# Row scan of a four-layer network: buffers of eight rows instead of four, work rows in another tensor

**Trace summary.** One profiled execution on the slowest core, in us unless ns is written; L12 is line 12 of the kernel. 1 busy time (PEld: TensorE's weight loads), 2 busy tenths in 40 slices (PEclk: granted clock), 3 DMA queues, 4 the chain that ended last, 5 costly groups with the idle time before them and its releaser, 6 DMA issues. The chain is left out here.

```text
span 8834.4 us, 200078 instructions
## 1 busy us (share of the span) xinstructions
PE 7381.1 (84%) x77472; PEld 3603.2 (41%) x77472; DVE 6421.9 (73%) x9298; ACT 5487.7 (62%) x6317; POOL 621.2 (7%) x279
## 2 busy tenths in 40 slices
PE   6987987986996897898798798699987778777877
PEld 2243243244244225325324334333334555555555
DVE  7977977986996897797797797677776545555454
ACT  6944963972991892793595496277775444444444
POOL 0000000000000000000000000155553000000000
PEclk9988988998997998898898898899999889888989
DMA  7827846854954972982883684477776423344442
GB/s 221 212 88 236 218 115 203 221 137 171 228 138 152 242 179 84 270 209 71 257 215 102 220 220 115 151 255 252 247 251 225 153 107 110 121 163 163 157 141 105
DMA packets 751644, 1574.26 MB, mean 178 GB/s; under 512 B 59280, under 2 KB 322704, under 8 KB 715920
## 3 DMA queue, kind: packets, MB, share of 16 engines
q1 hardware_dynamic: 750736, 1561.70, 58.8%
HBM read 1024.60 MB, written 536.87 MB: 177 GB/s over the span
## 5 line engine op out<-in xcount | busy, mean ns | idle before, releaser
L547 ACT ACTIVATE arena<-arena,spline_knots 128x2048 f32<-128x2048 f32 x1536 | 2971.1, 1997 | 191.3 <-DVE arena L507 190.9
L564 PE MATMUL ps<-arena,spline_weights 128*32 128x512 f32 x24576 | 2744.5, 595 | 24.4 <-ACT arena L547 24.4
L507 DVE TENSOR_SCALAR arena<-arena,spline_knots 128x2048 f32<-128x2048 f32 x1536 | 2059.2, 1342 | 250.0 <-PE ps L564 181.7
L564 PEld LDWEIGHTS ps<-arena,spline_weights 128*32 128x32 f32 x24576 | 747.2, 110 | 1940.5 <-issue 1603.4
L1114 PE MATMUL ps<-images,w_taps 128*128 128x512 f32 x2048 | 965.2, 620 | 147.9 <-ACT images L1057 87.5
L920 PE MATMUL ps<-images,wc_scaled 128*128 128x512 f32 x2048 | 975.5, 618 | 38.9 <-ACT arena L936 30.2
L1086 DVE SCALAR_TENSOR_TENSOR images<-ps,small,images 64x512 f32<-64x512 f32 x1024 | 768.0, 750 | 299.6 <-PE ps L1114 277.3
L656 DVE BATCH_NORM_STATS2 stats<-images 128x6 f32<-128x512 f32 x1024 | 615.8, 679 | 192.0 <-DMA images<-scanned 189.3
L679 PE MATMUL ps<-ident,images 128*128 128x128 f32 x4096 | 538.4, 287 | 200.3 <-DMA images<-scanned 151.2
L753 ACT ACTIVATE arena<-ps 128x512 f32<-128x512 f32 x1024 | 535.7, 603 | 271.7 <-PE ps L679 271.0
L1037 ACT ACTIVATE images<-images,row_shift,row_scale 128x256 f32<-128x256 f32 x1024 | 529.6, 594 | 256.8 <-DMA images<-mid 253.9
(11 more groups left out here) (115 smaller groups left out, 6991.6 us busy)
## 6 DMA issues: line engine op xcount, KB each, us to landing
arena<-turned_x SPq DMA_DIRECT2D x2048, 256.0 KB, 4.8
arena<-in_x SPq DMA_DIRECT2D x512, 256.0 KB, 4.5
turned_x<-images SPq DMA_DIRECT2D x128, 1024.0 KB, 7.4
mid<-images SPq DMA_DIRECT2D x32, 4096.0 KB, 26.9
images<-mid SPq DMA_DIRECT2D x64, 2048.0 KB, 11.6
scanned<-images SPq DMA_DIRECT2D x64, 2048.0 KB, 15.4
images<-scanned SPq DMA_DIRECT2D x128, 1024.0 KB, 11.7
out<-arena SPq DMA_DIRECT2D x512, 256.0 KB, 3.3
```

What stands on the lines that cost most here:

```text
L507: eng.tensor_scalar(SQ[n % 4], U4[i % 3], ktab[:, at + d:at + d + 1], ktab[:, at + 3 + d:at + 4 + d], ALU.max, ALU.min).then_inc(clamped, 1)
L547: eng.activation(SQ[n % 4], SQ[n % 4], ACT.Square, bias=ktab[:, at + 8 + d:at + 9 + d]).then_inc(squared, 1)
L564: last = eng.matmul(PS[q * C:(q + 1) * C, i % 4 * 2 + part, :], diag[:, at:at + C], SQ[n % 4][:, q * SC:(q + 1) * SC], start=(d == 0 and p ...
```

**Old kernel.**

- median of 3 runs: 8820.72 us (8813.09 to 8838.93)
- profiled execution, its own time / span: 8836.19 us / 8834.4 us
- busy: TensorE, VectorE, ScalarE, GpSimd: 7381.1, 6421.9, 5487.7, 621.2 us
- first load of the scan issued, first load of layer 3 issued: 5672.3 us, 6756.6 us
- scan: VectorE row sums (L1086): 768.0 us busy, 299.6 us idle before them
- scan: matmuls (L1114): 965.2 us busy, 147.9 us idle before them
- scan: normalising (L1037): 529.6 us busy, 253.9 us idle before it, until loads from `mid`
- loads of the scan, 64 of 2048 KB: 11.6 us from issue to landing (median)
- stores of the scan, 64 of 2048 KB: 15.4 us
- loads of layer 3, 128 of 1024 KB: 11.7 us

**Computes.**

```python
def _L2_conv_ref(inputs, w, b):          # inputs = _gn(x)
    rows = jnp.transpose(inputs, (1, 0, 2, 3))
    def step(carry, row):
        x = row + carry
        r = relu(conv_row(x) + b)        # 5 taps along the row, 32 -> 32 channels
        return (r, r)
    _, out_rows = lax.scan(step, zeros_like(rows[0]), rows)
    return jnp.transpose(out_rows, (1, 0, 2, 3))

x = x + _L0_conv_ref(_gn(x), ...)
x = x + _L1_conv_ref(_gn(x), ...)
x = x + _L2_conv_ref(_gn(x), w, b)
x = x + _L3_conv_ref(_gn(x), ...)        # FFT filter and 1x1 convolution, then gelu
```

**Patch.** The work rows of the scan (normalised rows `ROWS_Z`, sums `ROWS_V`, results `ROWS_R`) move from the tensor `images` (`X`) to the tensor `arena`. All of `images` then holds four input buffers of eight rows each (4 MB) instead of four of four rows. The scan loads and stores eight rows at a time: 32 loads and 32 stores in place of 64 each. The engines' work on each row is as before, with ScalarE's normalising still in steps of four rows; the loops have bodies of eight steps instead of four. In DRAM `scanned` is laid out by eights, so that a run of one image in one partition is 2 KB instead of 1 KB, in the scan's loads and in those of layer 3.

```diff
     mid = nc.dram_tensor("mid", [B, P, HW], F32, kind="Internal").ap()
-    scanned = nc.dram_tensor("scanned", [H // 4, P, B, 4 * J], F32, kind="Internal").ap()
+    scanned = nc.dram_tensor("scanned", [H // 8, P, B, 8 * J], F32, kind="Internal").ap()
     turned_x = nc.dram_tensor("turned_x", [P, 2 * HW], F32, kind="Internal").ap()
...
                     if layer == 3:
                         for k in range(8):
                             for e in range(2):
-                                src = scanned[k * 8:(k + 1) * 8, :, ds(p * 2 + e, 1), :].rearrange(
+                                src = scanned[k * 4:(k + 1) * 4, :, ds(p * 2 + e, 1), :].rearrange(
                                     "c p b n -> p c (b n)")
                                 dst = X[:, e * HW + k * 4 * CH:e * HW + (k + 1) * 4 * CH]
-                                eng.dma_start(dst.rearrange("p (c n) -> p c n", c=8), src)\
+                                eng.dma_start(dst.rearrange("p (c n) -> p c n", c=4), src)\
                                    .then_inc(fetched[e * 8 + k], 16)
...
         RC = RR * J
         NRC = H // RR
         JP = J + 1
-        ROWS_IN = [X[:, k * B * RC:(k + 1) * B * RC].rearrange("p (b n) -> p b n", b=B) for k in range(4)]
-        ROWS_Z = [X[:, (4 + k) * B * RC:(5 + k) * B * RC].rearrange("p (b n) -> p b n", b=B) for k in range(2)]
-        ROWS_V = [X[:, 6 * B * RC + k * B * JP:6 * B * RC + (k + 1) * B * JP].rearrange("p (b n) -> p b n", b=B)
+        NRP = NRC // 2
+        ROWS_IN = [X[:, k * 2 * B * RC:(k + 1) * 2 * B * RC].rearrange("p (b n) -> p b n", b=B) for k in range(4)]
+        ROWS_Z = [ARENA[:, k * B * RC:(k + 1) * B * RC].rearrange("p (b n) -> p b n", b=B) for k in range(2)]
+        AT_V, AT_R = 2 * B * RC, 2 * B * RC + 2 * B * JP
+        ROWS_V = [ARENA[:, AT_V + k * B * JP:AT_V + (k + 1) * B * JP].rearrange("p (b n) -> p b n", b=B)
                   for k in range(2)]
-        ROWS_R = [X[:, 6 * B * RC + 2 * B * JP + k * B * J:6 * B * RC + 2 * B * JP + (k + 1) * B * J]
-                  for k in range(4)]
+        ROWS_R = [ARENA[:, AT_R + k * B * J:AT_R + (k + 1) * B * J] for k in range(4)]
 
         def scan():
 
@@ -1000,6 +1001,9 @@
             reads = [w2s[:, d * P:(d + 1) * P] for d in range(2)]
             mid_rows = mid.rearrange("b p n -> p b n")
 
+            def rows_in(s):
+                return ROWS_IN[s // 2][:, :, s % 2 * RC:(s % 2 + 1) * RC]
+
             def product(g, r, parts=slice(0, P)):
                 return PS[parts, r % 2 * G + g, 0:IPG * J].rearrange("p (b j) -> p b j", j=J)
 
...
                 def _(eng):
                     def load(c, s, t):
                         eng.wait_ge(stored[s], (t + 1) * 16)
-                        eng.dma_start(ROWS_IN[s], mid_rows[:, :, ds(c * RC, RC)]).then_inc(fetched[s], 16)
+                        eng.dma_start(ROWS_IN[s], mid_rows[:, :, ds(c * 2 * RC, 2 * RC)]).then_inc(fetched[s], 16)
 
                     def store(c, s):
-                        eng.wait_ge(row_added, (c + 1) * RR + 4)
+                        eng.wait_ge(row_added, (c + 1) * 2 * RR + 4)
                         eng.dma_start(scanned[ds(c, 1)].squeeze(0), ROWS_IN[s]).then_inc(stored[s], 16)
                     for s in range(3):
                         load(s, s, 0)
-                    with eng.Fori(0, NRC // 4 - 1) as t:
+                    with eng.Fori(0, NRP // 4 - 1) as t:
                         for s in range(4):
                             load(t * 4 + s + 3, (s + 3) % 4, t + (1 if s else 0))
                             store(t * 4 + s, s)
                     for s in range(4):
                         if s == 0:
-                            load(NRC - 1, 3, NRC // 4 - 1)
-                        store(NRC - 4 + s, s)
+                            load(NRP - 1, 3, NRP // 4 - 1)
+                        store(NRP - 4 + s, s)
                     for s in range(4):
-                        eng.wait_ge(stored[s], (NRC // 4 + 1) * 16)
+                        eng.wait_ge(stored[s], (NRP // 4 + 1) * 16)
 
                 @block.scalar
                 def _(eng):
                     def normalise(c, s, t, part):
 
                         if part == 0:
-                            eng.wait_ge(fetched[s], (t + 1) * 16)
+                            if s % 2 == 0:
+                                eng.wait_ge(fetched[s // 2], (t + 1) * 16)
                             eng.wait_ge(rows[G - 1], c * RR + 4)
                         for b in range(part * 4, part * 4 + 4):
-                            last = eng.activation(ROWS_Z[s % 2][:, b, :], ROWS_IN[s][:, b, :], ACT.Identity,
+                            last = eng.activation(ROWS_Z[s % 2][:, b, :], rows_in(s)[:, b, :], ACT.Identity,
                                                   bias=row_shift[:, b:b + 1], scale=row_scale[:, b:b + 1])
                         if part == RR - 1:
                             last.then_inc(zr, 1)
 
-                    def four(t, end):
-                        for s in range(4):
+                    def eight(t, end):
+                        for s in range(8):
                             for r in range(RR):
-                                h = (t * 4 + s) * RR + r
+                                h = (t * 8 + s) * RR + r
                                 ahead = s + (1 if r < RR - 1 else 2)
-                                if not (end and ahead > 3):
-                                    normalise(t * 4 + ahead, ahead % 4, t + ahead // 4, (r + 1) % RR)
+                                if not (end and ahead > 7):
+                                    normalise(t * 8 + ahead, ahead % 8, t + ahead // 8, (r + 1) % RR)
                                 eng.wait_ge(row_added, h + 1)
                                 for g in range(G):
-                                    if end and s == 3 and r == RR - 1:
+                                    if end and s == 7 and r == RR - 1:
                                         eng.wait_ge(conv[g], h + 2)
                                     else:
 
@@ -1059,9 +1064,9 @@
                     for part in range(RR):
                         normalise(0, 0, 0, part)
                     normalise(1, 1, 0, 0)
-                    with eng.Fori(0, NRC // 4 - 1) as t:
-                        four(t, False)
-                    four(NRC // 4 - 1, True)
+                    with eng.Fori(0, NRC // 8 - 1) as t:
+                        eight(t, False)
+                    eight(NRC // 8 - 1, True)
 
                 @block.vector
                 def _(eng):
@@ -1071,9 +1076,9 @@
                         ch.link(eng.memset(product(g, 1), -3.0e38))
                     for v in ROWS_V:
                         ch.link(eng.memset(v, 0.0))
-                    with eng.Fori(0, NRC // 4) as t:
-                        for s in range(4):
-                            c = t * 4 + s
+                    with eng.Fori(0, NRC // 8) as t:
+                        for s in range(8):
+                            c = t * 8 + s
                             for r in range(RR):
                                 for g in range(G):
                                     if r == 0 and g == 0:
@@ -1091,22 +1096,22 @@
 
                 @block.gpsimd
                 def _(eng):
-                    with eng.Fori(0, NRC // 4) as t:
-                        for s in range(4):
+                    with eng.Fori(0, NRC // 8) as t:
+                        for s in range(8):
                             for r in range(RR):
-                                h = (t * 4 + s) * RR + r
+                                h = (t * 8 + s) * RR + r
                                 for g in range(G):
                                     eng.wait_ge(relu[g], h + 3)
-                                xr = ROWS_IN[s][:, :, r * J:(r + 1) * J]
+                                xr = rows_in(s)[:, :, r * J:(r + 1) * J]
                                 eng.tensor_tensor(xr, xr, ROWS_R[r % 4].rearrange("p (b j) -> p b j", b=B), ALU.add)\
                                    .then_inc(row_added, 1)
 
                 @block.tensor
                 def _(eng):
-                    with eng.Fori(0, NRC // 4) as t:
-                        for s in range(4):
+                    with eng.Fori(0, NRC // 8) as t:
+                        for s in range(8):
                             for r in range(RR):
-                                h = (t * 4 + s) * RR + r
+                                h = (t * 8 + s) * RR + r
                                 for g in range(G):
                                     eng.wait_ge(rows[g], h + 1 + 8)
                                     eng.wait_ge(relu[g], h + 1)
```

**Effect.** New time over old: 0.9849, so faster.

The changed kernel takes 8687.98 us (8684.53 to 8699.36, 4 runs) against 8820.31 us (8813.09 to 8838.93, 4 runs) of the kernel before: a ratio of 0.9849, 95% interval 0.9831 to 0.9867, or 132 us less. The forecast was 8702 us with a range of 8655 to 8765.

What follows compares the result with a forecast made beforehand. The scan was held bound by the turn-round of its four row buffers, not an engine. From 8820.7 us, net 101 less (scan 112 less, edges 6 and 5 more) and layer 3's 20 gave about 8700; likeliest 8702, range 8655 to 8765.

Steps and rivals of the forecast that it cites:

- The wait goes and the rows set the pace: Scan: the wait for loads should go and the row chain set the pace, 63 x (16.41 - 14.64) = 112 us less.
- Why the wait would go: Scan buffers: store and load exceed seven rows (25.6 us); with eight-row buffers, nineteen rows (69.5 us) cover about 54 us.
- Start and end of the scan: Edges of the scan: the doubled first load lands about 6 us later, the last store about 5 us later.
- Reads of layer 3: Last layer: reading 2 KB pieces instead of 1 KB saves 2 to 3 us for each of eight pairs, about 20 us.
- The other side: Scan: queues saturated, double-size transfers take double time, 16.4 us per four rows stays, total 8832 us; within 0.3% given 0.05.

**Why the prediction was right.**

**The main cause.** The kernel before lost its time in the scan to a closed round of one load and one store. A load waited for the store issued just before it, the next store stood behind that load in SyncE's queue, and so each chunk of four rows took (6749.2 - 5715.1) / 63 = 16.41 us where its rows need 14.65. The changed kernel still has this round, but with eight rows in it. Its store and load take 11.1 + 16.7 = 27.8 us one after the other, less than the 29.3 us that eight rows need, so each load has landed when the next store leaves, and the rows set the pace. Of four rows, a store and a load that ran apart took 6.4 + 9.6 = 16.0 us, more than 14.65, so they ran into each other and locked after six chunks. The scan went from 1084.3 to 982.3 us. That is 102 of the 137 us between the two profiled spans; layer 3 gave 34. With eight rows in a round but loads in 1 KB pieces again, the kernel had a ratio of 0.9851 to the one before, against 0.9849 for the change: the length of the round is enough, and the 2 KB pieces add nothing that shows.

**Why a longer round is cheaper.** Windows of the kernel before over one round of four rows, then of the changed kernel over most of one of eight (the last three columns are TensorE's granted clock, the share of the DMA engines that is busy, and GB/s):

```profile
core 0: us, PE busy (x) PEld busy (x) DVE busy (x) ACT busy (x) POOL busy (x), PEclk, DMA share, GB/s
6203.00:6205.00 2.00, 2.00 (x5) 0.75 (x4) 1.20 (x2) 2.00 (x5) 1.24 (x2) 0.79 0.49 126
6205.00:6216.00 11.00, 11.00 (x26) 4.17 (x24) 9.01 (x13) 7.16 (x14) 6.04 (x3) 1.00 1.00 336
6216.00:6219.00 3.00, 2.66 (x7) 1.06 (x6) 1.97 (x4) 3.00 (x7) 1.54 (x1) 1.00 0.19 82
```

```profile
6205.00:6212.50 7.50, 7.50 (x18) 2.85 (x16) 6.17 (x9) 6.62 (x14) 4.89 (x3) 1.00 0.98 419
6212.50:6216.50 4.00, 4.00 (x10) 1.44 (x9) 3.20 (x5) 3.56 (x7) 2.70 (x2) 1.00 0.50 184
6216.50:6229.00 12.50, 12.50 (x29) 4.95 (x28) 10.42 (x14) 10.84 (x21) 8.23 (x4) 1.00 0.96 306
6229.00:6232.40 3.40, 3.40 (x9) 1.43 (x8) 2.74 (x5) 3.22 (x6) 2.36 (x1) 1.00 0.12 45
```

Before, the engines are full for 11 us and move 336 GB/s; then they run empty for 3 us until the store is reported as landed, and need 2 us to fill again. Nothing else was allowed into those 5 us, and eight rows have them twice. The changed kernel has two slack stretches in eight rows: 4 us at 184 GB/s between store and load, and 3.4 us at 45 behind the load, part of which is its time to spare. A store and a load one after the other thus pay their ends once in eight rows instead of twice, 27.8 us against 2 x 16.0 = 32.0. The Trainium skill, "DMA: Bandwidth & Descriptors", section "Anatomy of one DMA", gives each transfer a fixed cost of about 2.0 us beside its bytes, mostly the receipt of the last write, for transfers issued by GpSimd. These are SyncE's, and no run here takes the cost apart; the 3 us at 82 GB/s are of the same order.

**The wait goes and the rows set the pace (forecast 112 us less).** Right in size: the new stores leave every (6641.2 - 5734.3) / 31 = 29.25 us, or 14.63 for four rows, and 63 x (16.41 - 14.63) = 112 us. The forecast took the pace from the first, undisturbed stores of the old scan, and they were the right measure.

**Why the wait would go: here the argument failed.** The prediction held that a buffer came round in seven rows, 25.6 us, and that its store and load, 15.4 + 11.6 us, took longer; with nineteen rows, 69.5 us, they would have time enough. By that, eight buffers of four rows, which come round in 23 rows, would have freed the scan as well. They didn't: with loads seven chunks ahead the stores still came every 16.8 us, the scan took 1036 us and the ratio was 0.9921. With loads six chunks ahead, so that a load waits for the last store but one, they came every 14.65 us, the scan took 972 us and the ratio was 0.9857. One load fewer in flight, and 51 us faster. The landing times that the prediction added were also not the transfers' own: apart, the same store takes 6.4 us and the same load 9.6 us. They are long because the two were locked together. What decides is not how many rows a buffer has, but whether a store and the load that waits for it fit into the time between two stores. That the sum came out right is in part luck: 112 us is the whole excess over the pace of the rows, and anything that removes the wait gives it back, whatever the cause. One link of the round rests on the program and the queue's timeline alone: no run issued the stores from another queue, where they would not stand behind a load.

**The lock is a matter of small margins.** The locked round was 1.76 us over the pace, and the changed kernel's store and load have 1.5 us to spare (29.3 - 27.8). The old kernel with 2 KB pieces in its scan loads alone (the same work, but without the real scan's result) had a scan of 979 us, as good as the change. It kept the pace for some fifty chunks and then locked at 15.6 us. So the four-row buffers weren't hopeless, and whoever saw only that run would have put the whole gain down to the pieces. In the other direction, with stores in runs of 1 KB the old round took 16.9 us, and the scan went to 1115 us.

**Start and end of the scan (forecast 6 and 5 us more).** Right: the first load is waited for 56.6 us against 49.8, and the way from the last store to layer 3's first load is 12.2 us against 7.5.

**Reads of layer 3 (forecast 20 us less).** Not shown beyond the scatter. The two profiles differ by 34 us there. The mean of three profiles with 2 KB reads is 19 us below that of five with 1 KB, but each kind spreads by as much or more. VectorE's wait for these loads did fall, from 189 to 164 us, and it did so in every kernel with 2 KB reads; TensorE's, 151 us before and 146 after, did not separate the two kinds. With the granted clock taken into account the estimate is 15 us. The 20 us of the forecast fit that, and the rest of the 34 us may be chance. As the measured median was 8688 us and the forecast 8702, the part that isn't settled is about as large as the difference between them.

**The move of the work rows.** It had no price to be seen: VectorE's row sums took 750 ns each in either tensor, and the undisturbed pace is 14.65 us in both. It is what freed the room. It isn't the cause either: the kernel with eight buffers of four rows has its work rows in the other tensor too, and with loads seven chunks ahead it kept its slow round.

**The other side.** The case against the change was that transfers of twice the size take twice the time, so that the scan keeps 16.4 us for four rows. It had the right suspect, the turn-round, but a store and a load of 4 MB take 27.8 us together, where two locked rounds of 2 MB took 32.8.

**What to carry to other kernels.**

When loads and stores share buffers and a queue, look at which store a load waits for, not only at how many buffers there are: a load that waits for the store just issued makes a closed round whatever the depth, and one load less in flight can free it. Add up one store and one load that ran apart, and compare the sum with the time that the engines take between two stores: here 16.0 us against 14.65 locked after six chunks, 16.1 with 2 KB pieces after some fifty, and 27.8 against 29.3 not at all. If it is only a little over, larger transfers, longer runs or a looser wait each remove all or nearly all of the loss, as each did here alone, and together they can't remove more than there is. Landing times of transfers that run together aren't costs to be summed, since they hold each other's time.

**What the runs showed of the hardware.**

A pattern of transfers can drift unseen for a long time and then tip: the four-row buffers with 2 KB pieces kept 14.65 us for some fifty chunks, while the load slipped from 6.5 to 13.6 us behind its store, and took 15.6 us from then on, with nothing changed in the program. Pieces of 1 KB did not hold loads back that had the DMA engines to themselves: the first loads of the scan before, several in the queue, moved 350 GB/s, and a single 4 MB load in 2 KB pieces of the changed kernel moved 306 GB/s in the middle of its way. Beside a store they told: in the locked round a load landed in 11.6 us with 1 KB pieces and in 10.6 with 2 KB, and the store behind it kept SyncE's queue for 2.3 us (median) in one case and for 0.36 in the other. For stores the length of the run in DRAM told: 2 MB in runs of 1 KB instead of 16 KB took the locked store from 15.4 to 16.1 us from issue to landing. The Trainium skill, "DMA: Bandwidth & Descriptors", section "Bandwidth", advises transfers of 1 MiB and more. The traces show that going from 2 MB to 4 MB can still be worth 102 us in 64 chunks where every transfer's end is waited for; with the looser wait, six chunks ahead, the scan was as fast with 2 MB.
